# Routed experts: four experts by sequences at the end in place of three, and the last output piece issued from ScalarE's queue

## The diff under test

Four experts (4 to 7) instead of three (5 to 7) are computed first for sequence 0 and then for sequence 1 at the end. Sequence 0 is then complete after 12 groups (index 0 to 11) instead of 13, and VectorE's rotation of it stands after unit 52 instead of 56. The second of the two output pieces of sequence 1 is issued by ScalarE behind its copies, instead of by SyncE behind the first piece.

```diff
-LAST = 3
+LAST = 4
 GL = GROUPS - LAST * B
 SCALED = UNITS - FC
 FIRST_DONE = GROUPS - LAST
...
-SWAP_AT = UNITS - 8
+SWAP_AT = UNITS - 12
 PIECES = (slice(0, 384), slice(384, T))
...
             sp.dma_start(out[:, 0], out_sb[:, 0]).then_inc(out_stored, 16)
-            for n, cols in enumerate(PIECES):
-                sp.wait_ge(out_ready, n + 1)
-                sp.dma_start(out[:, 1, cols], out_sb[:, 1, cols]).then_inc(out_stored, 16)
+            sp.wait_ge(out_ready, 1)
+            sp.dma_start(out[:, 1, PIECES[0]], out_sb[:, 1, PIECES[0]]).then_inc(out_stored, 16)
             sp.wait_ge(out_stored, 3 * 16)
...
             for cols in PIECES:
                 nc.scalar.copy(out_sb[:, 1, cols], o_ps[-1][:, cols]).then_inc(out_ready, 1)
+            act.wait_ge(out_ready, 2)
+            act.dma_start(out[:, 1, PIECES[1]], out_sb[:, 1, PIECES[1]]).then_inc(out_stored, 16)
```

## The program it belongs to

```python
probs = jax.nn.softmax(h_flat @ router_w, axis=-1)
gates, idx = jax.lax.top_k(probs, TOPK)
combine = ...                                  # tokens x experts, two non-zero gates per token
hid = jax.nn.relu(jnp.einsum('nd,edf->nef', h_flat, exp_w1) + exp_b1)   # 128 -> 512
eout = jnp.einsum('nef,efd->ned', hid, exp_w2) + exp_b2                 # 512 -> 128
y = jnp.einsum('ned,ne->nd', eout, combine)
x = x + y.reshape(x.shape)
# then, per sequence b and per four features, with theta[b] and phi[b]:
out = jnp.stack([x0 * ct + x1 * st, -x0 * st + x1 * ct, x2 * cp + x3 * sp, -x2 * sp + x3 * cp], axis=-1)
```

## The kernel as it stood

| | |
|---|---|
| time, median of 3 | 110.17 us (110.01 to 113.02) |
| the profiled execution | 109.9 us, span 108.1 us |
| granted TensorE clock, mean | 0.998 |
| TensorE (PE) busy | 101.2 us, 94% of the span |
| VectorE (DVE) busy | 81.8 us, 76% |
| ScalarE (ACT) busy | 81.9 us, 76% |
| GpSimd (POOL) busy | 72.1 us, 67% |
| the chain that ended last | PE 73%, DVE 15%, ACT 6% of the span |
| POOL, low weights of the eighth expert | done at 64.8 us |
| POOL, from its add at 69.40 to its add at 91.32 | works with gaps of 0.1 us at most |

### One profiled run, no edit

One profiled execution on the slowest core, in us unless ns is written; L12 is line 12 of the kernel. 1 busy time (PEld: TensorE's weight loads), 2 busy tenths in 40 slices (PEclk: granted clock), 3 DMA queues, 4 the chain that ended last, 5 costly groups with the idle time before them and its releaser, 6 DMA issues.

```text
span 108.1 us, 1581 instructions
## 1 busy us (share of the span) xinstructions
PE 101.2 (94%) x448; PEld 78.7 (73%) x448; DVE 81.8 (76%) x183; ACT 81.9 (76%) x147; POOL 72.1 (67%) x107
## 2 busy tenths in 40 slices
PE   5998689979999999999999999999999999999980
PEld 2363578858886888888888888888888888888640
DVE  1489989898998679886836986868686777499950
ACT  3236659996998996969699969696969699996641
POOL 4648919919707649997895894378999899704500
PEclk9999999999999999999999999999999999999999
DMA  3997996000000397992000000000000000002002
GB/s 77 327 356 199 419 417 261 2 0 6 0 3 12 102 259 278 393 422 108 0 0 0 0 0 3 0 0 0 6 0 0 0 0 0 0 3 97 0 0 97
DMA packets 4024, 10.40 MB, mean 96 GB/s; under 512 B 560, under 2 KB 1072, under 8 KB 4016
## 3 DMA queue, kind: packets, MB, share of 16 engines
q1 hardware_dynamic: 3824, 10.25, 25.7%
q0 software_dynamic: 64, 0.00, 0.6%
q10 hardware_dynamic: 128, 0.05, 0.2%
HBM read 9.75 MB, written 0.56 MB: 95 GB/s over the span
## 4 chain that ended last, share of the span: by engine, by line
PE 73%; DVE 15%; ACT 6%; issue 3%; ACTq 0%; DVEq 0%
PE o_all L912 37%; PE z_ps L912 36%; DVE hid_lo L829 3%; ACT z_ps L587 2%; ACT hid_hi L585 2%; DVE rest L798 1%; DVE xn_tok L678 1%; DVE stats L654 1%; DVE red L779 1%; DVE mask L782 1%; DVE h_lo L740 1%; DVE t_stats L686 1%; ACT h_hi L531 1%; DVE h_all L746 1%; ACT out_sb L635 0%
## 5 line engine op out<-in xcount | busy, mean ns | idle before, releaser
L829 DVE TENSOR_TENSOR hid_lo<-z_ps,hid_hi 128x512 fp32r<-128x512 f32 x60 | 40.5, 687 | 14.6 <-ACT z_ps L587 13.8
L585 ACT ACTIVATE hid_hi<-z_ps,packed 128x512 fp32r<-128x512 f32 x51 | 35.3, 693 | 11.6 <-PE z_ps L912 8.3
L587 ACT ACTIVATE z_ps<-z_ps,packed 128x512 f32<-128x512 f32 x60 | 39.5, 659 | 1.0
L912 PE MATMUL z_ps<-h_hi,w_hi 128*128 128x512 f32 x64 | 25.2, 394 | 1.4 <-ACT h_hi L531 1.4
L452 POOL TENSOR_TENSOR y_sum<-y_sum,weighted 128x512 f32<-128x512 f32 x14 | 18.1, 1294 | 11.7 <-DVE weighted L842 11.3
L912 PE MATMUL o_all<-hid_lo,w_hi 128*128 128x512 f32 x64 | 25.3, 395 | 0.6 <-DVE hid_lo L829 0.6
L912 PE MATMUL o_all<-hid_hi,w_hi 128*128 128x512 f32 x64 | 25.1, 392 | 0.0
L912 PE MATMUL z_ps<-h_hi,w_lo 128*128 128x512 f32 x64 | 24.9, 390 | 0.0
L912 PE MATMUL o_all<-hid_hi,w_lo 128*128 128x512 f32 x64 | 24.9, 390 | 0.0
L912 PE MATMUL z_ps<-h_lo,w_hi 128*128 128x512 f32 x64 | 24.6, 392 | 0.3 <-DVE h_lo L740 0.3
L363 POOL TENSOR_TENSOR w_lo<-w_raw,w_hi 128x512 fp32r<-128x512 f32 x16 | 20.6, 1290 | 1.2
(11 more groups left out here) (145 smaller groups left out, 83.7 us busy)
## 6 DMA issues: line engine op xcount, KB each, us to landing
w_raw<-exp_w_dram SPq DMA_DIRECT2D x8, 512.0 KB, 10.0
combine_all<-combine_dram SPq DMA_DIRECT2D x5, 512.0 KB, 9.7
combine_all<-combine_dram SPq DMA_DIRECT2D x6, 256.0 KB, 4.9
x_tok<-x_tokens_dram SPq DMA_DIRECT2D x2, 256.0 KB, 3.4
y_sum<-x_features_dram SPq DMA_DIRECT2D x1, 512.0 KB, 9.7
out_dram<-out_sb SPq DMA_DIRECT2D x1, 256.0 KB, 2.0
packed<-params_dram SPq DMA_DIRECT2D x1, 251.5 KB, 3.1
out_dram<-out_sb SPq DMA_DIRECT2D x1, 192.0 KB, 2.0
```

The source lines that it names most:

```text
L585: nc.scalar.activation(hid_hi[u % NH][:, :], z_ps[u % NZ][:, :], ACT.Relu, bias=bias)\
L587: nc.scalar.activation(z_ps[u % NZ][:, :], z_ps[u % NZ][:, :], ACT.Relu, bias=bias)\
L829: nc.vector.tensor_tensor(hid_lo[u % NH][:, :], hid, hid_hi[u % NH][:, :].bitcast(F32), ALU.subtract).then_inc(lo_ready, 1)
L912: return nc.tensor.matmul(o, l, r, start=start, stop=stop)
```

## Expected

The prediction took TensorE to set the end, with one pass every 0.23 us, and summed 110.17 + 2.98 (delay) - 0.30 (scaled units) - 0.27 (last piece's issue) = 112.6 us, range 111.7 to 113.6.

## Timing with the edit

Slower: a run takes 2.6% more time than it did.

| | before | changed |
|---|---|---|
| median of 6 executions each | 111.47 us (109.9 to 113.19) | 114.94 us (112.59 to 117.74) |
| ratio of the undisturbed executions | | 1.0255, 95% interval 1.0194 to 1.0316 |
| the profiled execution | 109.9 us, span 108.1 us | 115.58 us, span 113.8 us |
| its mean granted TensorE clock | 0.998 | 0.979 |

The change is slower, beyond its interval. The ratio rests on the two executions of the changed kernel that took 112.59 and 113.08 us (mean clock 0.996 in both); the other four, the profiled one among them, took 114.31 to 117.74 us with a clock of 0.979 to 0.985, and the median lies among these.

What follows compares the result with a forecast made beforehand.

Steps and rivals of the forecast that it cites:

- VectorE stands 4.95 us for GpSimd: Before sequence 0's rotation after unit 52, VectorE waits from 87.70 to about 92.65 for group 11; before, 0.94 us.
- TensorE's pass comes 2.98 us late, as one delay: The pass needing unit 53's low half, wanted at 91.44, comes at about 94.42; VectorE keeps up behind it.
- 2.4 us of slack: Case for ending not slower: VectorE's wait falls into TensorE's slack, only the two gains are left, 109.6 us.
- The order of the experts costs nothing: Order of weights: claimed to cost nothing, since the eighth expert is split by 65 us.
- The tail gives back 0.30 us: At the scaled units, VectorE has no rotation backlog, so ScalarE doesn't stand 0.35 us; taken as 0.30.
- The last piece from ScalarE's queue gives 0.27 us: At the output, the last piece is issued at 105.65, not about 105.95 behind the first piece's issue: 0.27 us.
- 112.6 us, with a range up to 113.6: Predicted time of the whole kernel, range 111.7 to 113.6; chance of slower by over 2%: 0.64.
- an idle stretch of 3 us could lower the clock: Risk on the slower side: TensorE's idle stretch could lower its granted clock, 0.998 before, and lengthen the tail; no size given.
- the two gains: Time given back at the end: 0.30 us at the scaled units and 0.27 us at the last piece's issue.

## Afterwards

### Why the delay came as predicted and the time did not

The main cause: with the rotation of sequence 0 placed four units earlier, VectorE stands 4.97 us for the last group of that sequence, which GpSimd adds no earlier than before, and TensorE, which sets the end, is held 2.98 us. In the executions that make the median, passes at half clock behind that idle stretch add another 1.5 us or more. With the rotation put back after unit 56 and all else of the change kept, the kernel took 109.74 us, ratio 1.0034 (0.9986 to 1.0082). With the rotation left where the change puts it and GpSimd adding that group two operations earlier, it took 109.93 us, ratio 1.0031 (0.9975 to 1.0086).

Step by step:

- *VectorE stands 4.95 us for GpSimd.* Right: 4.97 us. GpSimd works through one fixed list, and the end of that group's add didn't move.
- *TensorE's pass comes 2.98 us late, as one delay.* Right: 2.98 us (due at 92.86, came at 95.84), and VectorE kept up behind it. That the loss is the excess over a slack was seen at two lengths of the wait: 4.97 us of standing held TensorE 2.98 us, 2.10 us held it 0.12 us, a slack of 1.99 and 1.98 us. The prediction named 2.4 us of slack for the case in which nothing is lost; that is the time from the low half (89.06 before) to its pass (91.44), of which the rotation's own work takes a part, so a wait has only 2.0 us.
- *The order of the experts costs nothing.* No cost was seen: with four experts by sequences kept and the rotation put back after unit 56, TensorE waited no longer than in the kernel before, and the ratio was 1.0034.
- *The tail gives back 0.30 us.* Nearly: from the last first-product pass to the last copies it went from 4.72 to 4.46 us, 0.26 us, in the changed kernel and in the one with the rotation put back alike.
- *The last piece from ScalarE's queue gives 0.27 us.* Wrong in size. From the last copies to the end there are 3.1 us before and after. With this edit alone the stretch was 3.04 us, and the kernel's ratio 0.9994 (0.9958 to 1.0029). The piece is issued earlier, but takes 2.0 us to land in place of 1.8. The Trainium skill, "DMA: Bandwidth & Descriptors", section "Issuing engines are not separate DMA queues", says that DMAs of all issuing engines run on the same 16 DMA engines and that another issuer saves only the time to issue. The trace agrees: of the 0.27 us by which the piece was to be issued earlier, about 0.06 us reached the end.
- *112.6 us, with a range up to 113.6.* Too low for the median of 114.94 us. This is the step that failed: that an idle stretch of 3 us could lower the clock was said, but the sum took it at nothing, without a reason, and the range didn't hold it either. Behind TensorE's idle stretch of 2.81 us the granted clock fell to 0.50, the lower of the two levels (1.2 of 2.4 GHz), and seven passes took 3.10 us in place of 1.59: 1.51 us; in the second profile it was 1.73 us. With 1.51 us for the clock and the two gains as measured, the sum is 110.17 + 2.98 + 1.51 - 0.26 - 0.06 = 114.34 us, beyond the range's end of 113.6. The clock fell in 7 of 10 executions of the changed kernel (mean clock 0.954 to 0.985, times 114.31 to 117.74 us); the other three took 112.51 to 113.08 us, where the sum had put the time. Two of the seven were profiled; in one the clock fell at the end of the idle stretch, in the other 0.8 us behind it. For the other five the fall is read from the mean. With the idle stretch filled by 12 matmuls of zeros the delay stayed, the clock was 0.997 or more in all of 8 executions, and the two medians were 112.76 and 112.69 us. The Trainium skill, "TensorE: Matmul & The Clock Gate", section "What's actually happening", describes a gate with just two rates, set by how busy the engine has lately been; the trace agrees, as no stretch here settled at anything but 0.50 and 1.00.

Not all of the spread is this. Both profiled executions of the changed kernel also had a slow start, worth 1.42 and 1.26 us by 92 us, and so had the profile of the run with the rotation put back (eight matmuls of zeros took 3.30 us, where the kernel before took 1.90), whose clock then stayed full until the last microseconds. So a slow start is not the change's. It fits that one of the seven took 114.31 us, the sum with the clock, and the other six 115.4 us or more; but whether the start was slow in the unprofiled ones, and whether a slow start makes the later fall likelier, stays open. What made one execution of the changed kernel 117.74 us, and one with the idle stretch filled 115.38 us at a full clock, stays open: neither left a profile. Of the difference of 5.7 us between the two profiled spans, 4.2 us (2.98 + 1.51 - 0.26) is the change's. Where the clock doesn't fall it is 2.98 - 0.26 = 2.72 us, a ratio of 1.0247 to 110.17 us, against the ratio of 1.0255 (1.0194 to 1.0316) measured on such executions.

### What to carry to other kernels

Work that is moved earlier on an engine is only earlier if its input is: look up when the producer's list delivers, take the wait from there, and charge the bottleneck engine with what exceeds its slack. Where that leaves TensorE idle for some microseconds in the midst of dense matmuls, put the half-clock passes behind it (here 1.5 and 1.7 us) into the likeliest case and not only into the range's end, and give a median for a kernel whose executions then fall into two kinds. Filling the gap with matmuls of zeros kept the clock here, but not the 2.98 us of delay: the wait itself is what to remove.

### What the runs showed of the hardware that was not expected

An idle stretch of TensorE of 2.8 us was enough for the clock to halve at it, seen in both profiles of the changed kernel, and by the mean clock in 7 of 10 executions but not in all, with the same instructions; with the stretch filled it was seen in none of 8. What decides between the executions was not tried. The fall came at no fixed place: in one profile before the pass that ends the stretch (at 95.84 us; the row from 95 us already reads 0.72), in the other only when four passes, from 95.67 us on, had started. The clock came back while the passes ran: shortly before 99 us in the first, at about 100 us in the second.

The row of the granted clock can read full while matmuls run at a rate like that of the half clock. At the start of the profiled execution of the changed kernel the records show matmuls of 512 columns at some 0.41 us each (3.30 us for eight; 1.90 us in the trace before), in stretches in which the row of the granted clock reads 1.00:

```profile
10.00:11.00 1.00, 1.00 (x5) 0.76 (x5) 0.82 (x5) 0.67 (x4) 1.00 (x1) 1.00 0.97 345
11.00:12.00 1.00, 1.00 (x4) 0.40 (x3) 0.97 (x7) 0.50 (x4) 1.00 (x2) 1.00 1.02 414
12.00:13.00 1.00, 1.00 (x4) 0.36 (x3) 0.96 (x5) 0.39 (x1) 0.92 (x3) 1.00 1.03 422
```

The run with the rotation put back shows the same: 3.30 us for the eight, and rows of 1.00. In the second profile of the changed kernel the eight took 3.59 us, and there the row read 0.50. The full DMA share beside it isn't the reason: in the kernel before, passes of 512 columns start 0.23 us apart from 12 to 13 us with a DMA share of 0.99. So the durations, not the clock's row, tell the rate at the start.
